# Router logits with the gate columns stationary, an earlier last turn, and an earlier row drain for tile 9

### Which function is being tuned?

```python
hidden = recurrence(x, ...)                       # [2, 1024, 256]
out = swiglu(hidden, shared_gate_up, shared_down)        # inner width 938
logits = einsum('bsd,ed->bse', hidden, gate_weight)      # 8 experts
probs = softmax(logits)
top_p, sel = top_k(probs, 2); top_p = top_p / (sum(top_p) + 1e-8)
for e in range(8):
    y = swiglu(hidden, experts_gate_up[e], experts_down[e])
    out = out + weight_of(e) * y
x = x + out
```

### Which lines change?

Three things. The logits are computed with the gate columns stationary and 512 tokens moving, four products per half; the result, 8 partitions of 1024 tokens, is copied to SBUF by VectorE and turned back by eight small transposes. The turn of the last tile stands ahead of the down product of the tile before it, with its parts in memory of their own and its down product in bank 0. In tile 9 the row turns stand ahead of the down product and their drain ahead of ScalarE's sum.

```diff
+FLAT_AT = ((5, 6), (2, 3))
+ROWS_FIRST = 9
+        flat_logits = [W[0:E, a5 + 8 * P * q:a5 + 8 * P * q + BLK] for q in range(HALVES)]
+        h_T_last = work[:, 0:IC * P].bitcast(F16).rearrange("p (s c t) -> p s c t", s=2, c=IC)
 # ScalarE
                 drain_x(k + 1)
+                if k == ROWS_FIRST:
+                    drain_rows(ROWS[k])
                 high_at(k, 0)
                 sum_h(k)
...
-                if k in ROWS:
+                if k in ROWS and k != ROWS_FIRST:
                     drain_rows(ROWS[k])
...
+            high_h(KT - 1, h_T_last)
             act.wait_ge(added, 16 * (KT - T - RING + 1))
             drain_y(KT - 2, (KT - 2) % RING)
-            high_h(KT - 1)
             act.wait_ge(added, 16 * (KT - T - RING + 2))
-            drain_y(KT - 1, (KT - 1) % RING)
+            drain_y(KT - 1, (KT - 1) % RING, 0)
 # VectorE
+            def copy_logits(half):
                 dve.wait_ge(logits_done, half + 1)
                 dve.wait_ge(rec_done, NB * DC)
+                for q, b in enumerate(FLAT_AT[half]):
+                    ins = V.tensor_copy(flat_logits[q], ps[0:E, b * BANK:b * BANK + BLK])
+                ins.then_inc(logits_flat, 1)
+            def keep_logits(half):
+                dve.wait_ge(logits_turned, half + 1)
                 V.tensor_copy(rt[:, 7, half * P // 2:(half + 1) * P // 2], bank(*LOGITS_AT, P // 2))\
                     .then_inc(logits_kept, 1)
...
-                if k == 1:
-                    keep_logits(0)
                 if k in SCANS:
                     run_logs(1, SCANS.index(k))
                 h_scales(k)
                 low_at(k, 1)
                 maxima_at(k, 1)
+                if k == LOGITS:
+                    copy_logits(1)
                 if k >= 1:
                     low_h(k - 1)
                 if k in SCANS:
                     run_logs_back(1, SCANS.index(k))
+                if k == 0:
+                    copy_logits(0)
+                if k == 1:
+                    keep_logits(0)
...
-            low_h(KT - 1)
+            low_h(KT - 1, h_T_last)
 # TensorE
             def logits(half):
-                where, col = LOGITS_AT
-                for t in range(half * T // 2, (half + 1) * T // 2):
+                for q, b in enumerate(FLAT_AT[half]):
                     for c in range(DC):
-                        ins = M(bank(where, col + t % (T // 2) * E, E), hT[:, c, t * P:(t + 1) * P], gatew[:, c, :],
+                        t = (half * HALVES + q) * BLK
+                        ins = M(ps[0:E, b * BANK:b * BANK + BLK], gatew[:, c, :], hT[:, c, t:t + BLK],
                                 start=(c == 0), stop=(c == DC - 1))
                 ins.then_inc(logits_done, 1)
+            def turn_logits(half):
+                pe.wait_ge(logits_flat, half + 1)
+                where, col = LOGITS_AT
+                for t in range(T // 2):
+                    q, r = divmod(t, BLK // P)
+                    ins = nc.tensor.transpose(bank(where, col + t * E, E), flat_logits[q][:, r * P:(r + 1) * P],
+                                              ident[0:E, 0:E])
+                ins.then_inc(logits_turned, 1)
...
+                if k - 1 == LOGITS:
+                    pe.wait_ge(y_ready, k - 2)
+                    turn_logits(1)
                 up(k, shared, k == 0)
...
+                if k == 1:
+                    turn_logits(0)
...
+                if k == ROWS_FIRST:
+                    pe.wait_ge(silu_ready, k + 1)
+                    turn_rows(ROWS[k])
                 if k >= 2:
                     down(k - 2, shared, k == 2)
...
-                if k in ROWS:
+                if k in ROWS and k != ROWS_FIRST:
...
                 if k == LOGITS:
-                    pe.wait_ge(y_ready, k - 1)
+                    pe.wait_ge(h_ready, k + 1)
                     logits(1)
...
+            turn_h(KT - 1)
             down(KT - 2, place_of(slot_of_tile(KT - 2)))
-            turn_h(KT - 1)
-            down(KT - 1, place_of(slot_of_tile(KT - 1)))
+            down(KT - 1, place_of(slot_of_tile(KT - 1)), parts=h_T_last, to=0)
```

More of the change, by code:

```diff
@@ L352, in adaln_ffn_moe @@
         logits_done = sem("logits_done")
+        logits_flat = sem("logits_flat")
+        logits_turned = sem("logits_turned")
         logits_kept = sem("logits_kept")
@@ L762, in sum_h, with drain_y, high_h @@
                 A(work[:, 0:I], h, ACT.Abs, accum_out=h_inv[:, 0:1]).then_inc(h_summed, 1)
-            def drain_y(i, u):
+            def drain_y(i, u, b=6):
                 act.wait_ge(d_done, i + 1)
                 act.wait_ge(yscale_ready, i + 1)
-                A(yb[:, u, :], bank(6, 0, D), ACT.Copy, scale=y_scale[:, bass.ds(i, 1)]).then_inc(y_ready, 1)
-            def high_h(k):
+                A(yb[:, u, :], bank(b, 0, D), ACT.Copy, scale=y_scale[:, bass.ds(i, 1)]).then_inc(y_ready, 1)
+            def high_h(k, to=h_T):
                 act.wait_ge(t_done, k + 1)
-                A(h_T[:, 0].rearrange("p c t -> p (c t)"), ps[:, 4 * BANK:6 * BANK], ACT.Copy).then_inc(hT_high, 1)
+                A(to[:, 0].rearrange("p c t -> p (c t)"), ps[:, 4 * BANK:6 * BANK], ACT.Copy).then_inc(hT_high, 1)
             def norm_h(k):
@@ L1120, in make_rows @@
                     .then_inc(meta_ready, n)
-            def keep_logits(half):
+            def copy_logits(half):
                 dve.wait_ge(logits_done, half + 1)
                 dve.wait_ge(rec_done, NB * DC)
+                for q, b in enumerate(FLAT_AT[half]):
[3 more added lines that the diff above has]
+                dve.wait_ge(logits_turned, half + 1)
                 V.tensor_copy(rt[:, 7, half * P // 2:(half + 1) * P // 2], bank(*LOGITS_AT, P // 2))\
@@ L1262, in take_meta, with low_h @@
                 V.tensor_copy(dst[:, one], xin[:, u, DST:DST + 1].bitcast(I32)).then_inc(meta_ready, 1)
-            def low_h(k):
+            def low_h(k, to=h_T):
                 dve.wait_ge(hT_high, k + 1)
                 n = (IC - 1) * P
-                V.tensor_tensor(h_T[:, 1, 0:IC - 1].rearrange("p c t -> p (c t)"), ps[:, 4 * BANK:4 * BANK + n],
-                                h_T[:, 0, 0:IC - 1].rearrange("p c t -> p (c t)"), ALU.subtract)
-                V.scalar_tensor_tensor(h_T[:, 1, IC - 1], h_T[:, 0, IC - 1], sel_h[:, 0:1],
+                V.tensor_tensor(to[:, 1, 0:IC - 1].rearrange("p c t -> p (c t)"), ps[:, 4 * BANK:4 * BANK + n],
+                                to[:, 0, 0:IC - 1].rearrange("p c t -> p (c t)"), ALU.subtract)
+                V.scalar_tensor_tensor(to[:, 1, IC - 1], to[:, 0, IC - 1], sel_h[:, 0:1],
                                        ps[:, 4 * BANK + n:6 * BANK], ALU.mult, ALU.add).then_inc(hT_low, 1)
@@ L1520, in up, with down @@
                 product(1, at).then_inc(u_done, 1)
-            def down(i, at, first=False):
+            def down(i, at, first=False, parts=h_T, to=6):
                 pe.wait_ge(hT_low, i + 1)
-                if not first:
+                if not first and to == 6:
                     pe.wait_ge(y_ready, i)
@@ L1528, in down @@
                     for part, low in ((0, 0), (0, 1), (1, 0)):
-                        M(bank(6, 0, D), h_T[:, part, c, :], Wh[:, bass.ds(at + (a + low * DU), D)],
+                        M(bank(to, 0, D), parts[:, part, c, :], Wh[:, bass.ds(at + (a + low * DU), D)],
                           start=(c == 0 and part == 0 and low == 0), stop=False)
                 a = 2 * ((PAIRS - 1) * PAIR + I) + D + DU
-                ins = M(bank(6, 0, D), h_T[:, 1, IC - 1, :], Wh[:, bass.ds(at + a, D)], start=False, stop=True)
+                ins = M(bank(to, 0, D), parts[:, 1, IC - 1, :], Wh[:, bass.ds(at + a, D)], start=False, stop=True)
                 ins.then_inc(d_done, 1)
```

### What did one profiled run look like?

How to read it: one execution, slowest core, us unless ns; L and a number is a source line. 1 busy time by engine, 2 the same in 40 slices (tenths; PEclk the granted TensorE clock), 3 DMA queues, 4 the chain that set the end, 5 groups by cost and what they waited for, 6 DMA issues and landing times.

```text
span 655.9 us, 12525 instructions
## 1 busy us (share of the span) xinstructions
PE 608.1 (93%) x3762; PEld 379.7 (58%) x3763; DVE 459.2 (70%) x960; ACT 468.8 (71%) x682; POOL 157.1 (24%) x176
## 2 busy tenths in 40 slices
PE   5996989978989998997999999999999999999984
PEld 2442334435557665665666666666666666666653
DVE  1898998797768577976887768677686686633330
ACT  1798964889696474676888687796877868866661
POOL 2070000000021115576232222222222222222222
PEclk9999899999899799999899999999999999999998
DMA  8990005010003812238826261211211121111112
GB/s 292 376 341 0 1 0 212 34 48 17 1 9 84 305 15 75 76 105 249 267 35 213 33 213 33 32 32 33 32 29 31 29 35 29 32 33 17 17 17 24
DMA packets 26448, 56.74 MB, mean 87 GB/s; under 512 B 3344, under 2 KB 22672, under 8 KB 25008
## 3 DMA queue, kind: packets, MB, share of 16 engines
q1 hardware_dynamic: 16896, 44.74, 19.3%
q0 software_dynamic: 9520, 11.61, 11.2%
HBM read 37.44 MB, written 18.89 MB: 86 GB/s over the span
## 4 chain that ended last, share of the span: by engine, by line
PE 51%; DVE 1%; issue 1%; ACT 0%; POOLq 0%; DVEq 0%; ACTq 0%
PE ps L1506 29%; PE ps L1529 15%; PE ps L1540 5%; PE ps L1497 1%; PE ps L1532 1%; DVE h_T L1267 0%; ACT h_T L771 0%; POOLq L118 0%; DVE work L1244 0%; ACT yb L767 0%; DVE weight_slots L1015 0%; DVE weight_slots L1013 0%; DVE h_T L1270 0%; DVEq L118 0%; DVEq L1274 0%
## 5 line engine op out<-in xcount | busy, mean ns | idle before, releaser
L1506 PE MATMUL ps<-weight_slots,xT 128*128 (+1 forms) x1320 | 278.0, 367 | 8.3 <-ACT weight_slots L716 3.1
L1506 PEld LDWEIGHTS ps<-weight_slots,xT 128*128 128x128 f16 x1320 | 129.8, 99 | 137.3 <-issue 9.7
L1529 PE MATMUL ps<-weight_slots,h_T 128*128 (+1 forms) x1155 | 137.1, 274 | 7.6 <-DVE h_T L1270 7.4
L1529 PEld LDWEIGHTS ps<-weight_slots,h_T 128*128 128x128 f16 x1155 | 110.7, 98 | 22.4 <-issue 5.7
L565 POOL DMA_INDIRECT out_rows<-yb,idx x39 | 61.4, 1573 | 238.5 <-ACT yb L767 180.7
L1244 DVE TENSOR_TENSOR work<-work,ps 128x938 f32<-128x938 f32 x55 | 62.2, 1131 | 68.6 <-PE ps L1506 57.5
L1267 DVE TENSOR_TENSOR h_T<-ps,h_T 128x896 f16<-128x896 f32 x55 | 59.9, 1088 | 50.7 <-ACT h_T L771 50.4
L762 ACT ACTIVATE work<-work 128x938 f32<-128x938 f32 x55 | 54.1, 983 | 39.6 <-DVE work L1244 39.5
L701 ACT ACTIVATE xT<-ps 128x512 f16<-128x512 f16 x55 | 32.8, 596 | 52.2 <-PE ps L1497 52.2
L708 ACT ACTIVATE weight_slots<-weight_slots,wscale (+1 forms) x64 | 56.9, 893 | 13.3 <-DVE weight_slots L1008 8.6
L757 ACT ACTIVATE work<-ps,gup_inv 128x938 f32<-128x938 f32 x55 | 57.0, 1037 | 10.5 <-PE ps L1506 10.2
(11 more groups left out here) (206 smaller groups left out, 688.8 us busy)
## 6 DMA issues: line engine op xcount, KB each, us to landing
weight_slots<-in_experts SPq DMA_DIRECT2D x9, 2900.0 KB, 10.7
moved_rows<-weight_slots SPq DMA_DIRECT2D x1, 5070.0 KB, 28.4
xin<-moved_rows SPq DMA_DIRECT2D x39, 130.0 KB, 2.0
weight_slots<-in_x_t SPq DMA_DIRECT2D x4, 512.0 KB, 7.7
out_rows<-work SPq DMA_DIRECT2D x16, 128.0 KB, 1.8
weight_slots<-in_w_in_t SPq DMA_DIRECT2D x1, 1024.0 KB, 10.6
weight_slots<-in_w_out SPq DMA_DIRECT2D x1, 1024.0 KB, 10.4
weight_slots<-in_rec_w SPq DMA_DIRECT2D x1, 768.0 KB, 17.2
```

What stands on the lines that cost most here:

```text
L1506: ins = M(bank(2 * which + b, 0, HALF), xT[:, part, c, :], Wh[:, bass.ds(at + (a + low * I + b * HALF), HALF)], start=(c == 0 and part == ...
L1529: M(bank(6, 0, D), h_T[:, part, c, :], Wh[:, bass.ds(at + (a + low * DU), D)], start=(c == 0 and part == 0 and low == 0), stop=False)
```

### What were the times without the change?

| what | before |
|---|---|
| median of three runs | 661.57 us |
| profiled execution: time, span | 657.67 us, 655.9 us |
| mean granted TensorE clock | 0.98 |
| TensorE busy | 608.1 us (93%) |
| VectorE busy | 459.2 us (70%) |
| ScalarE busy | 468.8 us (71%) |
| GpSimd busy | 157.1 us (24%) |
| turns of inner activations, L1540, 440 of float32 128x128 | 57.0 us busy, 273 ns mean |
| logits products, L1472, 64 of float32 128x8 | 9.3 us busy, 287 ns mean |
| gate and up products, L1506: idle before them | 8.3 us, of it 2.6 us until VectorE's queue at L1020 |
| down products, L1529: idle before them | 7.6 us, of it 7.4 us until VectorE's h_T, L1270 |

### What was expected?

TensorE, busy 93% of the span, was taken as the bound. Terms 3.0 - 1.0 + 2.0 + 1.8 = 5.8 us, plus the allowance for the middle run, gave 655.2 from 661.57 us, between 650.5 and 660.0.

### Did it help?

Run time went down by 0.66%.

| | before | after |
|---|---|---|
| median of 20 runs each | 661.43 us | 657.06 us |
| ratio after to before | | 0.9934, 95% interval 0.9916 to 0.9951 |
| profiled execution: time, span | 657.67 us, 655.9 us | 657.6 us, 655.9 us |
| mean granted clock, profiled execution | 0.98 | 0.98 |
| TensorE busy | 608.1 us | 608.1 us |

What follows compares the result with a forecast made beforehand.

Steps and rivals of the forecast that it cites:

- Logits' products: Router, second half: four 512-column float32 products replace 32 narrow ones of 5.66 us and take about 1.9 us.
- Second half: Router's second half: next gate product 3.5 us sooner, turns give 1.0 back, perhaps another 1.3 from avoiding a low-clock start.
- First half: Router's first half: the gate waits for ScalarE's xT, so shorter products gain nothing and the turns add 1.0 us.
- Tile 9: Gate at 255.95 idles 3.07 us for the row drain; draining before the sum gains about 3.0, of which 2.0 stay.
- Tail: Last two down products: the earlier turn fills the second 2.6 us wait, some 2.5 us; scatter keeps 0.7, 1.8 gained.
- The strongest way to the other side: VectorE limits tiles 0 to 16, keeps all gains there; turns and low clock cost 3 us: 663 us, no own chance.
- 0.6 us more: Whole time: added to the summed gain because the middle of three earlier runs lies slightly above their mean.

### Why the kernel gained 4.4 us, and where the prediction was off

The forecast was 655.2 us, between 650.5 and 660.0 and 6.2 below the 661.43 that the kernel before has over 20 runs; measured were 657.06 us, 4.4 below, ratio 0.9934 (0.9916 to 0.9951). The direction was right, the sum too large, and its terms were off in both directions, so it is partly luck that the total came within 2 us. The traces give the router's two halves 2.4 us together (2.0 forecast), tile 9 nothing or less (2.0 forecast) and the tail 0.7 (1.8 forecast). Another 31 runs of the kernel before, to which the experiments are compared, have a median of 660.06 us, 3.0 above the change; so the size of the gain is known to about 1.5 us.

**The main cause, as the largest single term, is TensorE's granted clock.** The trace shows it at 1.00 or 0.50 (2.4 or 1.2 GHz). In the old form of the logits each product moved only 8 columns. The first half ran at 1.00 (3.69 us), and the clock fell to 0.50 behind it. In the second half, which followed 1.20 us of idle time, it fell 1.5 us after the start, so that its mean there was 0.64 although TensorE was busy 5.46 of 5.50 us. The 24 gate and up products behind each half took 6.65 and 6.33 us instead of 4.98. All five profiled kernels with 8 columns moving show the stretches with these products at 11.15 us or more (tile 1) and 17.41 us or more (tiles 5 and 6); all three kernels with wide operands show 9.49 and 12.70 to 13.52. With the tokens still stationary and the same 32 instructions, but 64 columns moving in place of 8, the first half took as long (3.74 against 3.69 us) and the products behind it 4.98 us. So it is not the stationary loads, and not the time that the logits take; the moving width is what is left, with the bank and the place of the copy as changes that were not tried apart. That kernel took 654.25 us against 660.06. Over the timed runs the mean granted clock was 0.9737 before (31 runs) and 0.9824 with the change (20 runs), worth 4.3 us at the 0.49 us for each 0.001 of clock that a fit over all runs gives. The work that the new form adds costs much of that back: taken to one clock by that fit, the new logits alone make the kernel 2.8 us slower, and the whole change makes it 1.0 us slower.

**Net of what the new form adds, the clock leaves only part of the gain.** With the new logits alone the kernel took 658.41 us against 660.06, ratio 0.9988 (0.9956 to 1.002), an interval that includes no change. With the new order of the tail alone it took 657.41 us, ratio 0.9949 (0.9925 to 0.9973). With tile 9's new order alone it took 659.73 us. The three gains between the medians, 1.65, 2.65 and 0.33 us, add up to 4.6, close to the whole. The traces divide it the other way, 2.4 us to the logits and 0.7 to the tail, so which of the two gives more net is not settled.

The Trainium skill, "TensorE: Matmul & The Clock Gate", Part 1, says that a gate passes all or half of the pulses by how busy the array has been of late. The trace agrees on the levels, 1.00 and 0.50; it adds that the clock can fall while the profile shows the engine busy, 5.46 of 5.50 us.

Point by point:

- *Logits' products: "six such take 2.74 us", so about 1.9 us for four.* Wrong. The row counted instructions, and each float32 product is two of them; eight took 3.60 us. The first half was no shorter than before (3.69), and the second gained its 2.06 us from the clock.
- *Second half: the next gate product 3.5 us sooner, 1.0 given back for the turns, perhaps 1.3 gained by the clock; 3.0 in the sum.* Nearly so up to the end of the up products: 3.9 us gained, with the turns at 0.66. The gate product waited for the logits themselves (212.66 plus 3.60 us, start at 216.19), though, and not for ScalarE's drain, which ended at 215.89. But the down product that follows in tile 6 waited 1.64 us for the kept logits, whose copy stands behind the rows' scaling in VectorE's queue; the prediction had no term for it. Net 2.1 us.
- *First half: nothing gained, 1.0 us lost.* The turns cost 1.3 us with the wait for their copy, but 1.67 us came back by the clock, which this term left out. Net 0.4 us gained.
- *Tile 9: 3.0 us gained by draining the rows earlier, 2.0 kept behind VectorE.* This is the step that failed. The gap at tile 10's gate did go (12.42 to 9.19 us from the turn of tile 10's input to that of tile 11's), but with this edit alone the kernel took 659.73 against 660.06 us, ratio 0.9999 (0.997 to 1.0028). VectorE was busy 21.73 of 22 us from 257 to 279 us before the change; TensorE arrived 3 us early and waited for VectorE, 0.89, 0.82 and 1.58 us at three down products (one wait of 0.99 us there before). By the turn of tile 16's input the trace of the full change was 0.1 us behind that of before, counted from tile 10's. With VectorE's weight maxima of tiles 10 to 12 cut short, the same edit was worth 2.3 us (657.94 to 655.64). In tile 11 a trip of the maxima through memory also ends where it ended before (280.91 against 280.41 us), though it began 1.05 us earlier (271.50 against 272.55); its second leg took about 5.0 us from issue to use and not 3.0, with the second pass of row sends under way (first send at 273.71, before at 277.81). That these sends slow it was not tried apart.
- *Tail: the last turn moved ahead fills the second wait, 1.8 us gained.* In the trace 0.7 us: TensorE ended 2.8 us sooner, but the last scatter started 4.50 us behind the one before it, whose landing it must await, and that one came later by the turn ahead of its product. The mean of six profiles with the old order is 0.6 us above that of two with the new one, and the one of them in which both down products ran at full clock ends about 1 us sooner than the new order does (28.80 against 29.72 and 29.89 us). Timed alone the new order gained 2.65 us between the medians, 1.7 taken to one clock. The timed size fits the term, but no trace shows the 1.8; why runs gain more than the traces stays open.
- *The strongest way to the other side, 663 us with VectorE as the limit from tile 0 to 16.* True from tile 10 to tile 13, and in tile 6 for one wait; not in tile 0 to 5, where the clock gave back more than the turns cost.
- *0.6 us more, because the middle of three runs lay above their mean.* Not borne out: 20 runs have a median of 661.43 us beside the 661.57 of the three.

The two profiled executions could not show the gain by their spans, 655.9 us both: that of before was granted full clock in a stretch of fillers (2.75 us) where the other seven kernels were slowed (4.29 to 4.97 us). The Trainium skill, "TensorE: Matmul & The Clock Gate", Part 1, says that the number of slow products at the start of one kernel varies between its runs. The stretches here vary likewise, but in mid-kernel. The profile of before, at clock 0.98, stands above all but one of 31 timed runs of that kernel, which lie between 0.969 and 0.982.

### What carries over to other kernels?

A chain of matmuls with very few moving columns can look busy and still cost the clock, for itself and for what follows. Look at the granted clock of the stretch and of the one behind it. Try to widen the moving side, even with copies, before turning the operands round: 64 columns in place of 8 cost 0.05 us here, and the kernel took 654.25 us, against 658.41 with the operands turned round. A gap closed on the busiest engine is only worth what the other queues can follow: before counting it, sum the next engine's load in the stretch behind the gap, and if that is full, expect little. Compare two single traces by the stretches between fixed points and not by their spans, and look at how much such a stretch varies among kernels that do not differ in it.

### What did the hardware show that was not expected?

- Behind 32 float32 products of 8 columns at full clock the granted clock fell to 0.50 in tile 1. In the second half it fell among them, to a mean of 0.64 with TensorE busy 5.46 of 5.50 us. With 64 or 512 columns it was 1.00 in and behind both halves.
- A 128x64 float32 product costs as much as a 128x8 one: 32 instructions in 3.74 and 3.69 us at full clock.
- A gap of 3.1 to 3.4 us at tile 10's gate was followed by 24 products in 4.98 us in two traces and in 6.29, 6.64 and 7.80 us in three. Where it was closed, in three traces, they took 4.96 to 4.97 us. The sum of idle times does not show that cost.
- The same holds at the end: a down product behind 2.6 us of idle time took 2.48 us or from 3.84 to 4.15 us.
- Where the last scatter waited for the one before it to land, the two started 4.50 and 4.52 us apart.
